# The spread of the inverse roots in the expand stage: three bf16 parts and one bf16 product in place of an fp32 product

## Chip, cores and metric

The kernel runs on one NeuronCore of a Trainium2 chip. The metric is the device time of one execution in microseconds (us). Its engines are called TensorE (PE: matrix products, PEld: loading of their stationary operand), VectorE (DVE), ScalarE (ACT), GpSimd (POOL) and SyncE (SP, which issues transfers). Each engine works through its own queue in order, and engines wait for each other on semaphores.

## What is computed

The program has two layers, each on `x` of shape 2 x 96 x 256 x 256 (fp32) after a group norm: attention in patches with a convolutional MLP, then a clustering layer. The change lies in the front part of that MLP, where `y` is the normed token and `acc` the sum of the attention's patches:

```python
x2 = acc * fh[None, None, :, None] * fw[None, None, None, :]
tok2 = x2.transpose(0, 2, 3, 1).reshape(b, h * w, c)
m = jnp.mean(tok2, axis=-1, keepdims=True)
v = jnp.var(tok2, axis=-1, keepdims=True)
y = (tok2 - m) / jnp.sqrt(v + EPS) * norm2_w + norm2_b
y = jax.nn.gelu(y @ fc1_w + fc1_b, approximate=False)      # 96 -> 192 channels
...                                                        # depthwise 5x5, second product, sum
```

So each pixel has one factor, `1 / sqrt(v + EPS)`, which multiplies its 96 channels.

## The kernel before

Six stages follow each other: statistics, first norm, attention, expand (`stage_expand`), convolution, contraction, and then the clustering layer. The expand stage makes the norm above, the product with `fc1_w` and the gelu, and writes the 192 hidden channels and the sum `u` of the input and the attended map to memory.

It runs over 64 steps (`CH`) of four image rows of both images, 2048 pixels, cut into four tiles of 512 (`T`). Channels lie on partitions. All tiles are double (`U = 2`). The work of one step t, spread over several steps of the queues:

- SyncE loads `xin` and `ain` (lines 950, 951; 768 KB each) for step t two steps ahead, and stores `hida` and `hidb` (lines 956, 959). The order on its queue is: loads of t + 2, stores of t - 1. A strip of 32 rows overlaps the next by four, so that one step in seven has its hidden rows stored to two places.
- VectorE makes `tin = xin * gain + ain` (line 1099, four times, two operands in SBUF).
- GpSimd makes `ut = xin + tin` (line 971, one instruction of 2048 columns) as soon as the fourth `tin` is there, and issues its store (line 973).
- TensorE takes the mean off (`centre`, line 1007, into `pc`), ScalarE squares (line 1054, into `sq`), TensorE sums the squares over channels (line 1023, into `pv`): tile s comes to rows 32 s to 32 s + 31, and all 32 rows are alike.
- ScalarE makes the inverse root as `exp(-0.5 * ln(pv + eps))` (lines 1062 and 1064, into `rstd`, 128 x 512 fp32). Ln and Exp need another table than Gelu, so line 1059 loads that table ahead of them and line 1065 loads Gelu's behind them.
- TensorE spreads row 32 s of `rstd` over 96 channels (`share`, line 1014, into `pr`). The stationary operand `sel` has ones in every 32nd row and zeros elsewhere. There are two calls of `share` in a step, each with two products in different rows of the array, and `pr` has two buffers.
- VectorE makes `yt = (tin + shift) * pr` (line 1107, four times, one operand in PSUM).
- TensorE multiplies by the weights (`hidden_a`, line 993, four products to 128 channels; `hidden_b`, line 1000, two pairs to 64), and ScalarE applies the gelu with bias (line 1049).

The order on TensorE's queue in step t is written out by hand: the four products of line 1023 for t; then twice: hidden_a (t - 1), centre (t + 1), hidden_a (t - 1), centre (t + 1), share (t), hidden_b (t - 1). VectorE's order is four `tin` of t + 1, then four `yt` of t. ScalarE's is: table, Ln, Exp (t), table, then gelu (t - 1) and square (t + 1) in turn.

Of the kernel before, what the change touches and what calls it, by code (L numbers as in the profile page):

```python
# [19 lines left out]
BF16 = mybir.dt.bfloat16  # L20
# [37 lines left out]
def constants():  # L58

    ident = np.eye(P, dtype=np.float32)  # L60
    groups = np.zeros((C, C), np.float32)
    for g in range(0, C, GROUP):
        groups[g:g + GROUP, g:g + GROUP] = 1.0 / GROUP
    centre = (np.eye(C) - np.full((C, C), 1.0 / C)).astype(np.float32)
    mean = np.full((C, C), 1.0 / C, np.float32)
    part, halves = np.arange(P), P // B // (C // GROUP)
    pairs = (part[:, None] // halves == part[None] // halves).astype(np.float32) / halves
    fold = (part[:, None] % (P // B) // halves == np.arange(C)[None] // GROUP).astype(np.float32) / halves
    batch = (part[:, None] // (P // B) == np.arange(B)[None]).astype(np.float32)
    odd = (np.arange(P)[:, None] // 32 % 2 == np.arange(2)[None]).astype(np.float32)  # L70
    sel = np.zeros((P, C), np.float32)
    sel[::32] = 1.0
    channel, feature = np.arange(P), np.arange(HD)
    same = (channel[:, None] // D1 == channel[None] // D1).astype(np.float32)
    headc = (feature[:, None] // D1 == np.arange(H1 * NC1)[None] // NC1).astype(np.float32)
    headc = np.ascontiguousarray(headc.reshape(HD // P, P, -1).transpose(1, 0, 2))
    first = np.broadcast_to(np.arange(NC1, 0, -1, dtype=np.float32), (P, 64, NC1)).copy()
    return dict(c_sel=sel, c_stack=np.tile(np.eye(32, dtype=np.float32), (P // 32, P // 32)), c_odd=odd, c_pairs=pairs, c_fold=fold, c_batch=batch, c_same=same, c_headc=headc, c_first=first, c_ident=ident, c_groups=groups, c_centre=centre, c_mean=mean)
# [11 lines left out]
def after(eng, s, per, t, k=0):  # L90

    v = t * per + k
    if not isinstance(v, int) or v > 0:
        eng.wait_ge(s, v)
# [783 lines left out]
def stage_expand(nc, e):  # L878
# [13 lines left out]
    with ExitStack() as ctx:  # L892
        def sb(name, shape, dt=F32):
            return ctx.enter_context(nc.sbuf_tensor(f"ex_{name}", shape, dt))

        def sem(name):
            return ctx.enter_context(nc.semaphore(f"ex_{name}"))
# [5 lines left out]
        hidb = sb("hidb", [P, U, PH, RT, B, PW])  # L903
        w1 = sb("w1", [C, MLP])
        w1n, w1c = sb("w1n", [C, MLP]), sb("w1c", [C, MLP])
        sel = sb("sel", [P, C])
        vecs = sb("vecs", [C, 2])
        fb = sb("fb", [P, 2])
        bias = sb("bias", [P, 2])
# [6 lines left out]
        loaded = [sem(f"loaded{m}") for m in range(U)]  # L916
        stored = [sem(f"stored{m}") for m in range(U)]
        u_out = [sem(f"u_out{m}") for m in range(U)]
        summed, joined, centred, squared, varied, logged, inverted, spread, normed, h_mm, h_act = (
            sem(n) for n in ("summed", "joined", "centred", "squared", "varied", "logged", "inverted", "spread", "normed", "h_mm", "h_act"))  # L920
        a = e.aps
# [14 lines left out]
        @block.sync  # L936
        def _(sp):
            for d, s in ((w1[:], a["L0_conv_fc1_w"]), (vecs[:, 0:1], column(a["L0_conv_norm2_w"])),
                         (vecs[:, 1:2], column(a["L0_conv_norm2_b"])), (fb[:, 0:1], column(a["L0_conv_fc1_b"][0:MA])),
                         (fb[0:MB, 1:2], column(a["L0_conv_fc1_b"][MA:MLP])), (fb[MB:P, 1:2], column(a["L0_conv_fc1_b"][MA:MLP])),  # L940
                         (sel[:], a["c_sel"])):
                sp.dma_start(d, s).then_inc(w_in, 16)

            for t in range(-U, CH + 1):
                m = t % U
                if 0 <= t + U < CH:
                    after(sp, summed, NT, t + 1)
                    after(sp, joined, 1, t + 1)
                    cols = slice((t + U) * HB, (t + U + 1) * HB)
                    sp.dma_start(xin[:, m, :].rearrange("c (b n) -> c b n", b=B), x4[:, :, cols]).then_inc(loaded[m], 16)  # L950
                    sp.dma_start(ain[:, m, :].rearrange("c (b n) -> c b n", b=B), a4[:, :, cols]).then_inc(loaded[m], 16)
                if 0 <= t - 1:
                    o = (m - 1) % U
                    after(sp, h_act, NH, t)
                    for k, r in places(t - 1):
                        sp.dma_start(hidden[0:MA, k, :, r * RUN:(r + RW) * RUN],
                                     hida[:, o].rearrange("c s r b w -> c s (r b w)")).then_inc(stored[o], 16)
                        for h in range(2):
                            sp.dma_start(hidden[MA:MLP, k, :, (r + RT * h) * RUN:(r + RT * h + RT) * RUN],
                                         hidb[h * MB:(h + 1) * MB, o].rearrange("c s r b w -> c s (r b w)")).then_inc(stored[o], 16)  # L960
            for m in range(U):
                sp.wait_ge(stored[m], issued(m, CH))
                sp.wait_ge(u_out[m], 16 * (CH // U))
# [12 lines left out]

        @block.tensor
        def _(pe):
            pe.wait_ge(prep, 3)
            for b in range(B):  # L980
                nc.tensor.matmul(pc[:, 0, b:b + 1], e.centre[:], e.shift0[:, b:b + 1], start=True, stop=True)
            nc.tensor.matmul(pc[:, 1, 0:MLP], e.centre[:], w1n[:], start=True, stop=True)
# [1 line left out]
            for h in range(2):  # L984
                mm = nc.tensor.matmul(pv[h * MB:(h + 1) * MB, 1:2], w1[:, MA:MLP], vecs[:, 1:2], start=True, stop=True)
            mm.then_inc(prep_mm, 1)
            pe.wait_ge(prep, 6)

            def hidden_a(t, o, s):
                k = s + s // 2  # L990
# [17 lines left out]

            def share(t, p):
                if p == 0:  # L1010
                    after(pe, inverted, 1, t, 1)
                after(pe, normed, NT, t, 2 * p)
                for s in (2 * p, 2 * p + 1):
                    mm = nc.tensor.matmul(pr[:, s % 2, :], sel[s * Q:(s + 1) * Q, :], rstd[s * Q:(s + 1) * Q, :], start=True, stop=True)  # L1014
                mm.then_inc(spread, 1)

            def step(t, m, has):
# [21 lines left out]

        @block.scalar  # L1040
        def _(act):
            act.wait_ge(prep, 6)

            def gelu(t, o, k):
                b, kind = divmod(k, 3)
                after(act, h_mm, NH, t, k + 1)
                src = ph[:, k % 2, :].rearrange("c (s r i) -> c s r i", s=PH, r=RT)
                dst = hidb[:, o, :, :, b, 1:1 + WB] if kind == 2 else hida[:, o, :, kind * RT:(kind + 1) * RT, b, 1:1 + WB]
                nc.scalar.activation(dst, src, ACT.Gelu, bias=bias[:, kind // 2:kind // 2 + 1]).then_inc(h_act, 1)

            def square(t, s):
                after(act, centred, NT, t, s + 1)
                after(act, varied, 1, t)
                nc.scalar.activation(sq[:, s, :], pc[:, s % 2, :], ACT.Square, bias=bc[:, s // 2:s // 2 + 1]).then_inc(squared, 1)

            def step(t, m, has):
                o = (m - 1) % U
                if has(t):
                    act.preload_act_table_set("natural_log_exp_and_others")
                    after(act, varied, 1, t, 1)  # L1060
                    after(act, spread, 2, t)
                    nc.scalar.activation(rstd[:], pv[:], ACT.Ln, bias=e.eps[:]).then_inc(logged, 1)
                    after(act, logged, 1, t, 1)
                    nc.scalar.activation(rstd[:], rstd[:], ACT.Exp, scale=-0.5).then_inc(inverted, 1)
                act.preload_act_table_set("gelu_and_others")
                if has(t - 1) and has(t - 3):
                    act.wait_ge(stored[o], issued(o, t - 2))
                for b in range(B):
                    for h in range(2):
                        if has(t - 1):  # L1070
                            gelu(t - 1, o, 3 * b + h)
                        if has(t + 1):
                            square(t + 1, 2 * b + h)
                    if has(t - 1):
                        gelu(t - 1, o, 3 * b + 2)
            for t in range(-1, CH + 1):
                step(t, t % U, lambda p: 0 <= p < CH)

        @block.vector
        def _(dve):  # L1080
            nc.vector.memset(hida[:], 0.0).then_inc(prep, 1)
            nc.vector.memset(hidb[:], 0.0).then_inc(prep, 1)
            dve.wait_ge(w_in, 16 * 7)
            nc.vector.tensor_scalar(w1n[:], w1[:], vecs[:, 0:1], None, ALU.mult).then_inc(prep, 1)
            dve.wait_ge(prep_mm, 1)
            nc.vector.tensor_copy(bc[:], pc[:, 0, 0:B]).then_inc(prep, 1)
            nc.vector.tensor_copy(w1c[:], pc[:, 1, 0:MLP]).then_inc(prep, 1)
            nc.vector.tensor_tensor(bias[:], pv[:, 0:2], fb[:], ALU.add).then_inc(prep, 1)
            dve.wait_ge(prep, 6)

            def step(t, m, has):
                n = (m + 1) % U
                if has(t + 1):
# [3 lines left out]
                    for s in range(NT):  # L1097
# [2 lines left out]
                            out=tin[:, n, sl], in0=xin[:, n, sl], scalar=e.gain0[:, s // 2:s // 2 + 1], in1=ain[:, n, sl],  # L1100
                            op0=ALU.mult, op1=ALU.add).then_inc(summed, 1)
                if has(t):
                    for s in range(NT):
                        after(dve, spread, 2, t, s // 2 + 1)
                        if s == 0:
# [794 lines left out]
```

## Time and profile before

| | |
|---|---|
| time, median of three runs | 8668.76 us (8653.19 to 8675.72) |
| the profiled execution's own time | 8654.24 us |
| its span, first to last instruction | 8652.7 us |
| busy share of the span | PE 90%, DVE 70%, ACT 58%, POOL 24% |
| granted TensorE clock, mean | 0.96 of full speed |

The profile is that of one execution. A row in order of time gives its start in us from the span's start, its length in us, the engine, the line of the kernel, the operation, what it writes and reads with shapes, and how many instructions were merged; in brackets stands the engine's idle time before it and what ended that. fp32 products stand as two instructions each. TensorE's granted clock is given as a share of 2.4 GHz, and has two levels, 1.00 and 0.50. Busy shares are means over stages that have different limits, so only the rows of the stage itself tell what a change in it is worth.

### The profile page before, as it was taken

Reading aid. Unit: us, or ns where it says so; the run is one execution under the profiler, and the core shown is the slowest. Engines: PE = TensorE matmul, PEld = TensorE weight load, DVE = VectorE, ACT = ScalarE, POOL = GpSimd, SP = SyncE. Lnnn points to the kernel's source line nnn. Section 1 sums busy time; section 2 is a strip of 40 time slices with the busy share of each in tenths; the row PEclk is TensorE's granted clock in tenths of the full one; section 3 lists DMA queues with packets and bytes.
Section 4 is the critical chain, followed back from the end, with each engine's and each line's share of the span. In section 5 each row is a group of like instructions: output and inputs, shape, how many; then the busy total and the mean of one; then the engine's idle time right before and its main releaser. Section 6 shows DMA issues by size and latency. Waiting matters only on the chain. (4 is left out here: it accounts for less than half of the span.)

```text
span 8652.7 us, 169308 instructions
## 1 busy us (share of the span) xinstructions
PE 7759.4 (90%) x49333; PEld 3819.5 (44%) x49333; DVE 6095.5 (70%) x12076; ACT 4991.5 (58%) x7652; POOL 2037.2 (24%) x2885
## 2 busy tenths in 40 slices
PE   2997999999999999997788979998886999979998
PEld 0333555555555555554222225553222444434444
DVE  6346888888888888886444446665454888868887
ACT  1995777777777777776676642222222444434443
POOL 0002444444444444444333322221000000000000
PEclk9997999999999999999999989999888999989999
DMA  7673334433444344431899989999998122112220
GB/s 272 202 211 103 113 113 126 128 113 114 122 129 116 113 117 129 121 114 64 265 286 271 278 243 311 308 309 289 300 304 239 29 58 58 44 44 58 58 58 29
DMA packets 1122689, 1376.95 MB, mean 159 GB/s; under 512 B 122498, under 2 KB 930626, under 8 KB 1103810
## 3 DMA queue, kind: packets, MB, share of 16 engines
q1 hardware_dynamic: 828592, 1049.24, 42.0%
q0 software_dynamic: 43984, 160.45, 6.7%
q10 hardware_dynamic: 250050, 166.55, 6.0%
q8 instruction: 22, 0.36, 0.0%
q14 instruction: 41, 0.34, 0.0%
HBM read 605.70 MB, written 483.26 MB: 126 GB/s over the span
## 5 line engine op out<-in xcount | busy, mean ns | idle before, releaser
L661 DVE TENSOR_REDUCE at_mx<-at_psS 128x2 f32<-128x512 f32 x2888 | 1920.5, 685 | 475.2 <-PE at_psS L484 443.3
L583 ACT ACTIVATE at_pr<-at_psT 128x1024 f32<-128x1024 f32 x1444 | 1441.8, 1027 | 88.0 <-PE at_psT L494 87.5
L484 PE MATMUL at_psS<-at_ks,at_qs 96*128 96x256 bf16 x5776 | 1121.4, 275 | 21.0 <-DVE at_mx L661 7.2
L494 PE MATMUL at_psT<-at_qs,at_ks 98*128 98x256 bf16 x5776 | 873.4, 273 | 15.0 <-ACT at_pr L583 1.4
L1202 PE MATMUL cv_ps<-cv_hin,cv_band 128*128 128x390 f32 x2304 | 775.7, 496 | 78.8 <-POOL cv_band L1190 70.6
L484 PEld LDWEIGHTS at_psS<-at_ks,at_qs 96*128 96x128 bf16 x5776 | 478.5, 98 | 825.4 <-DVE at_mx L661 393.2
L506 PE MATMUL at_psO<-at_pr,at_vs 128*32 128x256 f32 x11552 | 774.1, 385 | 0.0
L1240 DVE TENSOR_TENSOR cv_z<-cv_d,cv_hin 64x1152 f32<-64x1152 f32 x384 | 549.1, 1430 | 295.6 <-ACT cv_d L1219 289.6
L1630 ACT ACTIVATE cl_fsq<-cl_ps_p 128x512 f32<-128x512 f32 x512 | 303.6, 593 | 690.6 <-PE cl_ps_p L1503 690.5
L1319 PE MATMUL ct_ps<-ct_zin,ct_w 96*96 96x512 f32 x1024 | 540.0, 688 | 143.3 <-DMA ct_uin<-summed 141.6
L744 POOL CAST at_parts<-at_rest 128x512 f32 (+1 forms) x361 | 220.5, 611 | 1751.5 <-DVE at_rest L682 1734.1
L1202 PEld LDWEIGHTS cv_ps<-cv_hin,cv_band 128*128 128x128 f32 x2304 | 431.3, 190 | 424.2 <-issue 56.6
L1503 PE MATMUL cl_ps_p<-cl_g,cl_wft 97*128 97x512 f32 x1024 | 564.7, 634 | 48.0 <-ACT cl_g L1624 46.0
L494 PEld LDWEIGHTS at_psT<-at_qs,at_ks 98*128 98x128 bf16 x5776 | 529.4, 97 | 135.8 <-ACT at_pr L583 61.5
L1219 ACT ACTIVATE cv_d<-cv_ps,cv_bias 128x1170 f32<-128x1170 f32 x192 | 237.4, 1237 | 595.6 <-PE cv_ps L1202 583.7
L1503 PE MATMUL cl_ps_p<-cl_g,cl_wvt 97*128 97x512 f32 x1024 | 572.2, 642 | 0.8 <-DVE cl_fc L1705 0.5
L1107 DVE SCALAR_TENSOR_TENSOR ex_yt<-ex_tin,shift,ex_pr 96x512 f32<-96x512 f32 x256 | 264.3, 1110 | 404.7 <-PE ex_pr L1014 404.7
L1333 ACT ACTIVATE ct_uin<-ct_uin,ct_shift 96x1024 f32<-96x1024 f32 x128 | 140.0, 1140 | 537.1 <-DMA ct_uin<-summed 537.1
L971 POOL TENSOR_TENSOR ex_ut<-ex_xin,ex_tin 96x2048 f32<-96x2048 f32 x64 | 289.1, 4517 | 616.6 <-DVE ex_tin L1099 616.6
L746 POOL TENSOR_TENSOR at_parts<-at_rest,at_parts 128x512 f32 (+1 forms) x361 | 417.9, 1158 | 66.4 <-POOL at_parts L744 63.5
L541 PE MATMUL at_psM<-at_xw,at_wqk 97*128 97x512 f32 x722 | 391.9, 625 | 38.1 <-POOL at_xw L734 37.3
L506 PEld LDWEIGHTS at_psO<-at_pr,at_vs 128*32 128x32 f32 x11552 | 301.5, 109 | 278.6 <-issue 134.7
(217 smaller groups left out, 13514.7 us busy)
## 6 DMA issues: line engine op xcount, KB each, us to landing
at_qs<-at_parts SPq DMA_DIRECT2D x2166, 64.0 KB, 2.5
at_ks<-at_parts SPq DMA_DIRECT2D x2166, 64.0 KB, 2.5
cv_hin<-hidden SPq DMA_DIRECT2D x192, 594.0 KB, 5.2
hidden_sum<-cv_z ACTq DMA_DIRECT2D x192, 576.0 KB, 6.9
ct_zin<-hidden_sum SPq DMA_DIRECT2D x126, 768.0 KB, 22.9
hidden<-ex_hida SPq DMA_DIRECT2D x72, 1056.0 KB, 5.5
at_ys<-y_normed POOLq DMA_DIRECT2D x152, 384.0 KB, 6.7
stats_xin<-x SPq DMA_DIRECT2D x24, 2048.0 KB, 7.2
```

What stands on the lines that cost most here:

```text
L484: mm = nc.tensor.matmul(psS[:, u % 2, (h % 2) * TOK:(h % 2 + 1) * TOK], qs[0:KQ, m, h, b * TOK + nt * P:b * TOK + nt * P + P], ks[0:KQ, m, ...
L494: mm = nc.tensor.matmul(psT[:, u % 2, h % 2, kt * TOK:(kt + 1) * TOK], ks[0:KM, m, h, b * TOK + kt * P:b * TOK + kt * P + P], qs[0:KM, m, ...
L506: mm = nc.tensor.matmul(psO[h * VW:(h + 1) * VW, b * TOK:(b + 1) * TOK], vs[:, m, b * 2 + kt, h * VW:(h + 1) * VW], pr[:, 2 * b + h // 2, ...
L541: nc.tensor.matmul(psM[:], wqk[:], xw[:, n % 2, :], start=True, stop=True).then_inc(qk_mm, 1)
L583: nc.scalar.activation(pr[:, u].rearrange("p h k n -> p h (k n)"), psT[:, u % 2, :, :], ACT.Exp).then_inc(t_exp, 1)
L661: nc.vector.tensor_reduce(mx[:, 2 * hp:2 * hp + 2, b * 2 + nt], psS[:, u % 2, :].rearrange("p (h k) -> p h k", h=2), AX.X, ALU.max).then_i ...
L746: nc.gpsimd.tensor_tensor(part[:, 2, :], rest[:], part[:, 1, :], ALU.subtract).then_inc(qk_lo, 1)
L1202: mm = nc.tensor.matmul(ps[:, m % 2, j, 0:JN * NO].rearrange("p (k b o) -> p (k b) o", k=JN, b=B), band[:, m, sh].rearrange("p s r -> p (s ...
L1240: nc.vector.tensor_tensor(z[rows, m].rearrange("p k b w -> p (k b) w"), d[rows, m % 2].rearrange("p j (q o) -> p (j q) o", o=WB + 1)[:, :, ...
L1319: mm = nc.tensor.matmul(ps[:, s, :], w2[:, k, :], zin[:, m, k, :, s, :], start=(k == 0), stop=(k == G - 1))
L1503: nc.tensor.matmul(ps_p[:, u % 2, :], w[:, f * P:(f + 1) * P], g[:, m, h * T:(h + 1) * T], start=True, stop=True).then_inc(S["p_mm"], 1)
L1630: nc.scalar.activation(fsq[:, m, f, h * T:(h + 1) * T], ps_p[:, u % 2, :], ACT.Square).then_inc(S["f_sq"], 1)
```

## The change

The inverse root is split into three bf16 parts whose sum is exact, one part in each of the first three rows of a group of 32 (all rows of `rstd` in a group are alike). ScalarE copies `rstd` to bf16 (`rough`). VectorE then makes `left = rstd - rough` in rows 1 to 31 and `left = rstd` in row 0 of each group, by a factor of 0 or -1 for each partition; casts `left` to bf16 (`rough` again); and makes `thin = left - rough` from row 2 on and `thin = left` in rows 0 and 1, written as bf16. So row 0 holds the first part, row 1 the second, row 2 the third. The stationary operand is bf16 with ones in the first three rows of each group, and `share` is one bf16 product. `selb` holds the ones and the two columns of factors. TensorE's share and ScalarE's Ln wait for `thinned`, and `thin` waits until both shares of the step before are done.

```diff
+    sel = np.zeros((P, C + 2), np.float32)
+    sel[np.arange(P) % 32 < 3, :C] = 1.0
+    sel[np.arange(P) % 32 > 0, C] = -1.0
+    sel[np.arange(P) % 32 > 1, C + 1] = -1.0
...
-        sel = sb("sel", [P, C])
+        selb = sb("selb", [P, C + 2])
+        sel = ctx.enter_context(nc.sbuf_tensor("ex_sel", [P, C], BF16))
+        rough, thin = (ctx.enter_context(nc.sbuf_tensor(f"ex_{n}", [P, T], BF16)) for n in ("rough", "thin"))
+        left = sb("left", [P, T])
...
             def share(t, p):
                 if p == 0:
-                    after(pe, inverted, 1, t, 1)
+                    after(pe, thinned, 1, t, 1)
                 after(pe, normed, NT, t, 2 * p)
                 for s in (2 * p, 2 * p + 1):
-                    mm = nc.tensor.matmul(pr[:, s % 2, :], sel[s * Q:(s + 1) * Q, :], rstd[s * Q:(s + 1) * Q, :], start=True, stop=True)
+                    mm = nc.tensor.matmul(pr[:, s % 2, :], sel[s * Q:(s + 1) * Q, :], thin[s * Q:(s + 1) * Q, :], start=True, stop=True)
...
                     after(act, varied, 1, t, 1)
-                    after(act, spread, 2, t)
+                    after(act, thinned, 1, t)
                     nc.scalar.activation(rstd[:], pv[:], ACT.Ln, bias=e.eps[:]).then_inc(logged, 1)
                     after(act, logged, 1, t, 1)
                     nc.scalar.activation(rstd[:], rstd[:], ACT.Exp, scale=-0.5).then_inc(inverted, 1)
+                    after(act, inverted, 1, t, 1)
+                    nc.scalar.copy(rough[:], rstd[:]).then_inc(cast1, 1)
                 act.preload_act_table_set("gelu_and_others")
...
+            nc.vector.tensor_copy(sel[:], selb[:, 0:C]).then_inc(prep, 1)
...
                 if has(t):
+                    after(dve, cast1, 1, t, 1)
+                    nc.vector.scalar_tensor_tensor(out=left[:], in0=rough[:], scalar=selb[:, C:C + 1], in1=rstd[:],
+                                                   op0=ALU.mult, op1=ALU.add).then_inc(left1, 1)
+                    after(dve, left1, 1, t, 1)
+                    nc.vector.tensor_copy(rough[:], left[:]).then_inc(cast2, 1)
+                    after(dve, cast2, 1, t, 1)
+                    after(dve, spread, 2, t)
+                    nc.vector.scalar_tensor_tensor(out=thin[:], in0=rough[:], scalar=selb[:, C + 1:C + 2], in1=left[:],
+                                                   op0=ALU.mult, op1=ALU.add).then_inc(thinned, 1)
                     for s in range(NT):
```

The three operations stand on VectorE's queue behind the four `tin` of the next step and ahead of the step's own `yt`. Where the kernel waits for a count of preparations, the counts rise by one.

## Rows read from the trace of the kernel before

**Rows 1.** Lines 1062 and 971: count, duration ns min/median/max, first and last start.

```profile
L1062 ACT ACTIVATE ex_rstd<-ex_pv,eps x64: 687/687/688, 4149.5 to 5081.9; 128x512 f32<-128x512 f32 x64
...
L971 POOL TENSOR_TENSOR ex_ut<-ex_xin,ex_tin x64: 4491/4521/4533, 4143.8 to 5071.3; 96x2048 f32<-96x2048 f32 x64
```

**Rows 2.** Stretches of the expand stage: columns in the first line.

```profile
core 0: us, PE busy (x) PEld busy (x) DVE busy (x) ACT busy (x) POOL busy (x), PEclk, DMA share, GB/s
...
4260.00:4280.00 20.00, 17.62 (x61) 4.62 (x59) 8.95 (x10) 15.16 (x21) 5.18 (x2) 1.00 1.01 314
4280.00:4300.00 20.00, 14.85 (x41) 4.54 (x42) 8.00 (x10) 9.66 (x13) 5.16 (x2) 0.83 0.84 253
```

**Rows 3.** One step in order of time, all engines.

```profile
4608.34 1.10 PE L1014 MATMUL ex_pr<-ex_rstd,ex_sel 32*96 32x512 f32 x4
...
4609.49 2.06 DVE L1107 SCALAR_TENSOR_TENSOR ex_yt<-ex_tin,shift,ex_pr 96x512 f32<-96x512 f32 x2 [6.40 <-PE ex_pr L1014]
...
4610.38 1.06 PE L1023 MATMUL ex_pv<-ex_sq,mean 96*32 96x512 f32 x8
...
4611.21 1.28 ACT L1059 ACT_TABLE_LOAD   x1
...
4611.59 2.73 DVE L1099 SCALAR_TENSOR_TENSOR ex_tin<-ex_xin,gain,ex_ain 96x512 f32<-96x512 f32 x4
...
4613.23 0.63 ACT L1064 ACTIVATE ex_rstd<-ex_rstd 128x512 f32<-128x512 f32 x1
...
4614.42 4.52 POOL L971 TENSOR_TENSOR ex_ut<-ex_xin,ex_tin 96x2048 f32<-96x2048 f32 x1 [13.46 <-DVE ex_tin L1099]
...
4615.21 1.10 PE L1014 MATMUL ex_pr<-ex_rstd,ex_sel 32*96 32x512 f32 x4
4616.24 1.08 PE L1000 MATMUL ex_ph<-ex_yt,ex_w1c 96*64 96x512 f32 x4
...
4620.89 1.10 PE L1014 MATMUL ex_pr<-ex_rstd,ex_sel 32*96 32x512 f32 x4
```

**Rows 4.** Order of time: two places where VectorE overlaps GpSimd, two SBUF operands.

```profile
1109.88 2.49 POOL L800 TENSOR_TENSOR at_av<-at_av  x2 [0.29 <-POOL at_av L791]
...
1112.11 0.81 DVE L678 TENSOR_TENSOR at_rcp<-at_os,at_rcp 128x512 f32<-128x512 f32 x1 [0.17 <-ACT at_rcp L598]
...
4143.78 4.50 POOL L971 TENSOR_TENSOR ex_ut<-ex_xin,ex_tin 96x2048 f32<-96x2048 f32 x1 [33.78 <-DVE ex_tin L1099]
...
4146.70 2.12 DVE L1099 SCALAR_TENSOR_TENSOR ex_tin<-ex_xin,gain,ex_ain 96x512 f32<-96x512 f32 x1 [3.01 <-DMA ex_ain<-attended]
```

**Rows 5.** Lines 1099 and 678, same columns as rows 1.

```profile
L1099 DVE SCALAR_TENSOR_TENSOR ex_tin<-ex_xin,gain,ex_ain x256: 736/742/2125, 4141.0 to 5070.4; 96x512 f32<-96x512 f32 x128
...
L678 DVE TENSOR_TENSOR at_rcp<-at_os,at_rcp x361: 691/693/810, 762.6 to 4072.1; 128x512 f32<-128x512 f32 x181
```

**Rows 6.** Groups by line and shape: count, busy us, mean ns, idle before.

```profile
L604 ACT CAST at_parts<-at_psM 128x512 bf16<-128x512 f32 x361 | 211.6, 586 | 71.8 <-PE at_psM L541 60.7
...
L637 DVE CAST at_identb<-ident 128x128 bf16<-128x128 f32 x1 | 0.2, 158 | 0.0
```

**Rows 7.** Order of time, TensorE, part of a step at half clock.

```profile
4627.15 2.01 PE L1007 MATMUL ex_pc<-ex_tin,centre 96*96 96x512 f32 x2 [2.11 <-DVE ex_tin L1099]
...
4632.51 2.02 PE L1014 MATMUL ex_pr<-ex_rstd,ex_sel 32*96 32x512 f32 x4
4634.47 1.98 PE L1000 MATMUL ex_ph<-ex_yt,ex_w1c 96*64 96x512 f32 x4
4636.37 2.08 PE L993 MATMUL ex_ph<-ex_yt,ex_w1c 96*128 96x512 f32 x2
```

**Rows 8.** Two stretches of TensorE at half clock, columns as in rows 2.

```profile
6060.80:6067.60 6.80, 6.80 (x9) 2.21 (x10) 0.99 (x2) 1.97 (x2) 0.00 (x0) 0.50 1.05 271
...
4627.20:4640.80 13.60, 13.60 (x19) 4.02 (x20) 3.83 (x5) 5.25 (x8) 5.16 (x2) 0.50 0.87 260
```

**Rows 9.** Order of time, TensorE, contract stage: what precedes the first of these.

```profile
6060.69 8.78 PE L1319 MATMUL ct_ps<-ct_zin,ct_w 96*96 96x512 f32 x12 [2.92 <-DMA ct_uin<-summed]
```

More of the change, by code:

```diff
@@ L70, in constants @@
     odd = (np.arange(P)[:, None] // 32 % 2 == np.arange(2)[None]).astype(np.float32)
-    sel = np.zeros((P, C), np.float32)
-    sel[::32] = 1.0
+    sel = np.zeros((P, C + 2), np.float32)
+    sel[np.arange(P) % 32 < 3, :C] = 1.0
+    sel[np.arange(P) % 32 > 0, C] = -1.0
+    sel[np.arange(P) % 32 > 1, C + 1] = -1.0
     channel, feature = np.arange(P), np.arange(HD)
@@ L918, in stage_expand @@
         u_out = [sem(f"u_out{m}") for m in range(U)]
+        cast1, left1, cast2, thinned = (sem(n) for n in ("cast1", "left1", "cast2", "thinned"))
         summed, joined, centred, squared, varied, logged, inverted, spread, normed, h_mm, h_act = (
@@ L940, in _ @@
                          (fb[0:MB, 1:2], column(a["L0_conv_fc1_b"][MA:MLP])), (fb[MB:P, 1:2], column(a["L0_conv_fc1_b"][MA:MLP])),
-                         (sel[:], a["c_sel"])):
+                         (selb[:], a["c_sel"])):
                 sp.dma_start(d, s).then_inc(w_in, 16)
@@ L978, in _ @@
         def _(pe):
-            pe.wait_ge(prep, 3)
+            pe.wait_ge(prep, 4)
             for b in range(B):
@@ L986, in _ @@
             mm.then_inc(prep_mm, 1)
-            pe.wait_ge(prep, 6)
+            pe.wait_ge(prep, 7)
             def hidden_a(t, o, s):
@@ L1041, in _ @@
         def _(act):
-            act.wait_ge(prep, 6)
+            act.wait_ge(prep, 7)
             def gelu(t, o, k):
@@ L1088, in _ @@
             nc.vector.tensor_tensor(bias[:], pv[:, 0:2], fb[:], ALU.add).then_inc(prep, 1)
-            dve.wait_ge(prep, 6)
+            dve.wait_ge(prep, 7)
             def step(t, m, has):
```

## The prediction

> **What bounds the kernel now.** Only the expand stage is touched, so I read that stage alone: first its stretch and its slices, then one of its steps in order of time, then the rows that price what is added.
>
> The stage runs 64 steps. The Ln of line 1062 stands once in each, from 4149.5 to 5081.9 us [rows 1], so a step takes 932.4 / 63 = 14.8 us. In a slice of 20 us the DMA engines are busy all the time (1.01) while TensorE has its full clock [rows 2]: such steps are bound by transfers. In the next slice TensorE has 0.83 of its clock and the DMA share is 0.84 [rows 2]; there lies a step whose hidden rows are stored twice, one in seven, so that the next loads come late.
>
> One step that waits for no load shows the next bound [rows 3]. From one second share (line 1014, 4608.34) to the next (4620.89) is 12.55 us, and TensorE has no hole in it. The reader should see four things. The variance product (4610.38) is followed by two hidden_a and two centre products before the first share at 4615.21. Beside these ScalarE loads a table (4611.21) and runs Ln and Exp (until 4613.23 + 0.63 = 4613.86): the share's input is ready 1.35 us before its turn. VectorE makes the next step's four tin from 4611.59 to 4614.32. And GpSimd starts its sum ut 0.10 us later, at 4614.42, and works on it for 4.52 us, until 4618.94; it does so in all 64 steps [rows 1].
>
> **The change part by part.** *Share in bf16.* Removed: four fp32 products a step, in two pairs that start 1.03 us before what follows them (4615.21 to 4616.24 [rows 3]), 1.96 us at half clock [rows 7]. A pair stands as x4 instructions, two for each fp32 product. No row has a bf16 product of this width; one pass in place of this costs between a quarter (0.26 us, if each instruction is two passes) and a half (0.52 us). I take 0.30, near the quarter since the two products run side by side in different rows, and 0.5 at half clock. Gain: 0.73 us a pair, 1.46 us a step.
>
> *Copy on ScalarE.* One more pass over 128x512 with bf16 out: 586 ns by line 604 [rows 6], which reads PSUM; 630 ns by the Exp, which reads SBUF [rows 3]. Taken 0.59. It ends at 4613.86 + 0.03 + 0.59 = 4614.48, and VectorE sees it at about 4614.53. The gelu's table load behind it moves by 0.6 us, beside products that are in hand anyway.
>
> *Three operations on VectorE* (left, cast, thin), queued after the four tin and ahead of yt. left and thin are the operation of tin, two SBUF operands: 742 ns [rows 5]. The cast took 158 ns for 128 columns [rows 6], so for 512 between 0.30 us (were half of that a start-up and four columns as quick as two) and 0.63 us (four times 158); taken 0.40, nearer the low end since a start-up is in the 158. Alone, the three take 0.74 + 0.40 + 0.74 and two hand-overs of 0.05, so 1.98 us, and the first share would start at 4614.53 + 1.98 + 0.06 = 4616.57, 1.36 us later than now. That is about the 1.46 us that the two pairs give back: no change.
>
> *But they don't run alone.* left becomes ready at 4614.53, when ut has been running for 0.11 us. [Rows 4] show what a VectorE operation with two SBUF operands does beside a GpSimd operation that reads SBUF. A tin was issued at 4146.70, in the middle of a ut (4143.78 + 4.50 = 4148.28). It took 2.12 us, where the median is 0.742 [rows 5], and ended 0.54 us after ut. In the attend stage a product of line 678 was issued 0.26 us before the end of line 800's operations (1109.88 + 2.49 = 1112.37), took 0.81 us, where the median is 0.693 [rows 5], and ended 0.55 us after that end. The overlap was 1.58 us in one and 0.26 us in the other, and the remainder the same: the operation isn't slowed, it stands still until GpSimd is done. The expand stage has hardly a case now, since tin comes before ut and yt has one operand in PSUM.
>
> The Trainium skill, "SBUF — State Buffer", section "Who interferes with whom", has this as a rule: a VectorE instruction with two SBUF inputs and a GpSimd instruction that reads SBUF exclude each other, and the second to issue blocks until the first has finished. It speaks against this change, and the 2.12 us agree. By the same section a cast can block too, which no row here shows; with that, the order "left first" below would give 11.8 us in place of 11.4.
>
> So, counted from a step's second share as 0: the pair 0.30, then after 0.12 the two yt of 2.06 (both by [rows 3]), until 2.48. tin from 2.52 to 5.25. ut from 5.35 to 9.87. left until 9.87 + 0.55 = 10.42, cast until 10.87, thin, with no sum beside it, until 11.66, first share at 11.72. Then at full clock 0.30 for the pair and 4.65 from hidden_b (4616.24) to the second share (4620.89) [rows 3]: **16.67 us a step** in place of 12.55. TensorE's work runs out at 0.30 + (4615.21 - 4608.34 - 1.03) = 6.14, and it waits 5.6 us. Behind left on VectorE's queue stand yt, which needs the share, and the next tin, which comes after yt: nobody else waits.
>
> *The clock.* In the contract stage TensorE stood at half clock (0.50, that is 1.2 of 2.4 GHz) for 6.8 us after a wait of 2.92 us [rows 8, 9]; in this stage, after it had waited for a tin, for 13.6 us [rows 7, 8]. A wait of 5.6 us should bring that in every step, on the very stretch that sets the step, from the first share to the second. With all of that at half clock it takes 0.5 for the pair, 1.90 for hidden_b, 1.87 for the first hidden_a [rows 7] and 1.8 for each of the three products behind it (5.36 us for three like them from 4627.15 to 4632.51 [rows 7]), 9.67 in all: a step of 21.4 us. In [rows 7, 8] full clock was back at 4640.8, 4.4 us after the hidden_a that follows a hidden_b (4636.37). Here that makes 0.5 + 1.90 + 4.4 = 6.8 us at half clock, which do the work of 3.4: **a step of 16.67 + 3.4 = 20.07 us**.
>
> *Sum.* 63 x 20.07 = 1264 against 932.4: +332 us. Transfers hide under it: a step that they bind takes less than the mean of 14.8, and the second store of 1.6 MB, at the slice's 314 GB/s [rows 2], 5.2 us more, so at most 20.0. The late loads are in the 932.4 that is replaced, so they need no term. Preparation gains one small cast: nothing. The profiled execution took 8654.2 us (span 8652.7), 14.6 under the median of the three runs, 8668.8; on the median the sum is 8668.8 + 332 = **9001 us**.
>
> **The rivals.** *Blocked, but the clock holds.* 63 x 16.67 = 1050, +118: 8787 us. Against it: [rows 9], a shorter wait that cost the clock. For it: in the slice from 4260 TensorE was idle for 2.4 of 20 us and kept 1.00 [rows 2]. A clock that is back after half of the 6.8 us gives 18.4 us a step, 8896.
>
> *Left comes first.* The margin is 0.11 us, and where loads are late left is ready at once. Then ut waits for left (until 5.46 + 0.74 = 6.20), runs until 10.72, and thin stands until 11.27: share at 11.33, 63 x 0.39 = 25 us less, hardly another end.
>
> *No blocking*, since left has a bf16 operand, which no row shows in such an overlap, or since GpSimd is kept out until thin is done. Steps stay bound by transfers, 1.36 us against 1.46: 8650 to 8675 us.
>
> *Faster.* No blocking either, and half-clock stretches that gain. There centre, hidden_a and centre last 5.36 us [rows 7] from the first tin on, and the rest of tin with the chain 2.05 + 1.98 = 4.0, so the chain is covered and each pair gives 1.46 us net. In the nine steps after a double store that is 9 x 2.9 = 26 us; with the DMA share that is missing there (0.16 of 20 us, 3.2 us a step) up to 29: 8640 us. It decides as soon as thin is ready before the second centre ends, and [rows 4] say that it isn't.
>
> *bf16 gives nothing.* The pairs stay at 1.03: 63 x 1.46 = 92 us on top, 9093.
>
> **How the numbers follow.** Forecast, steps of 18.4 to 21.8 us, with the last rival and left first: 0.74. Blocked with a clock that mostly holds, 8780 to 8896: 0.12. No blocking: 0.10. Faster: 0.04. The range takes the first two: from 8787 to 9110 (half clock all through, 63 x 21.4 = 1348, +416, and the cast's upper bound, 63 x 0.23 = 14, and some for the spread of the runs). About 0.3% (26 us) is what a measurement of this kernel can tell from no change. Faster 0.04, same 0.10, slower 0.86.
>
> **What would show it.** In the changed trace: left of some 5 us in nearly every step, ending 0.55 us after ut; a share pair of about 0.3 us; TensorE idle for 5 to 6 us before the first share, released by thin; a granted clock well under 1.00 in every slice; Ln 20 us apart; the DMA share near 0.7, and tin without waits for loads. I am wrong if left takes 0.7 us beside a running ut, if thin ends before the second centre, or if the Ln stay some 14 us apart.

## The result, and the profile after

The changed kernel takes 9017.0 us (median of four runs, 9008.5 to 9032.2), the kernel before 8662.3 us beside it: a ratio of 1.0393, 95% interval 1.0367 to 1.0419. The profiled execution took 9014.8 us, 360.6 more than that of before. Nearly all of it lies in the expand stage: its Ln now stand from 4151.3 to 5442.2 us, 1290.9 us for 63 steps, 358.5 more than the stretch in [rows 1]. A step is 20.49 us in the mean.

One step of the changed kernel in order of time, and from 4639.51 on three rows of the next one; columns as in [rows 3]:

```profile
4612.70 0.41 PE L1020 MATMUL ex_pr<-ex_thin,ex_sel 32*96 32x512 bf16 x2
...
4613.04 1.08 PE L1006 MATMUL ex_ph<-ex_yt,ex_w1c 96*64 96x512 f32 x4
4613.15 2.07 DVE L1125 SCALAR_TENSOR_TENSOR ex_yt<-ex_tin,shift,ex_pr 96x512 f32<-96x512 f32 x2 [6.12 <-PE ex_pr L1020]
...
4615.05 1.13 PE L999 MATMUL ex_ph<-ex_yt,ex_w1c 96*128 96x512 f32 x2
4615.26 2.73 DVE L1108 SCALAR_TENSOR_TENSOR ex_tin<-ex_xin,gain,ex_ain 96x512 f32<-96x512 f32 x4
...
4616.90 0.63 ACT L1070 ACTIVATE ex_rstd<-ex_rstd 128x512 f32<-128x512 f32 x1
...
4617.56 0.62 ACT L1072 CAST ex_rough<-ex_rstd 128x512 bf16<-128x512 f32 x1
...
4618.09 4.49 POOL L977 TENSOR_TENSOR ex_ut<-ex_xin,ex_tin 96x2048 f32<-96x2048 f32 x1 [15.03 <-DVE ex_tin L1108]
...
4618.21 4.92 DVE L1113 SCALAR_TENSOR_TENSOR ex_left<-ex_rough,ex_selb,ex_rstd 128x512 f32<-128x512 bf16 x1 [0.21 <-ACT ex_rough L1072]
...
4623.16 0.60 DVE L1116 CAST ex_rough<-ex_left 128x512 bf16<-128x512 f32 x1
4623.89 0.75 DVE L1119 SCALAR_TENSOR_TENSOR ex_thin<-ex_rough,ex_selb,ex_left 128x512 bf16<-128x512 bf16 x1
...
4624.69 0.66 PE L1020 MATMUL ex_pr<-ex_thin,ex_sel 32*96 32x512 bf16 x2 [5.74 <-DVE ex_thin L1119]
...
4625.28 1.98 PE L1006 MATMUL ex_ph<-ex_yt,ex_w1c 96*64 96x512 f32 x4
...
4627.19 2.08 PE L999 MATMUL ex_ph<-ex_yt,ex_w1c 96*128 96x512 f32 x2
...
4633.18 0.41 PE L1020 MATMUL ex_pr<-ex_thin,ex_sel 32*96 32x512 bf16 x2
...
4639.51 0.74 DVE L1113 SCALAR_TENSOR_TENSOR ex_left<-ex_rough,ex_selb,ex_rstd 128x512 f32<-128x512 bf16 x1
...
4639.68 4.93 POOL L977 TENSOR_TENSOR ex_ut<-ex_xin,ex_tin 96x2048 f32<-96x2048 f32 x1 [16.14 <-DVE ex_tin L1108]
...
4640.28 4.61 DVE L1116 CAST ex_rough<-ex_left 128x512 bf16<-128x512 f32 x1
```

These rows answer to [rows 3]. GpSimd's sum starts at 4618.09, left is released by ScalarE's copy 0.12 us later and ends at 4623.13, which is 0.55 us after the sum (4618.09 + 4.49 = 4622.58). cast and thin follow, and TensorE, which had stood for 5.74 us, is released by thin at 4624.69. hidden_b then takes 1.98 us and hidden_a 2.08, where they took 1.08 and 1.13 before the wait (4613.04, 4615.05). From one second share (4612.70) to the next (4633.18) it is 20.48 us.

The added operations and the Ln in the changed kernel, columns as in [rows 1]:

```profile
L1068 ACT ACTIVATE ex_rstd<-ex_pv,eps x64: 687/687/688, 4151.3 to 5442.2; 128x512 f32<-128x512 f32 x64
...
L1072 ACT CAST ex_rough<-ex_rstd x64: 617/618/621, 4152.6 to 5443.6; 128x512 bf16<-128x512 f32 x64
...
L1113 DVE SCALAR_TENSOR_TENSOR ex_left<-ex_rough,ex_selb,ex_rstd x64: 741/4914/4936, 4153.3 to 5444.3; 128x512 f32<-128x512 bf16 x64
...
L1116 DVE CAST ex_rough<-ex_left x64: 426/596/4617, 4157.7 to 5445.1; 128x512 bf16<-128x512 f32 x64
...
L1119 DVE SCALAR_TENSOR_TENSOR ex_thin<-ex_rough,ex_selb,ex_left x64: 750/751/753, 4158.4 to 5445.5; 128x512 bf16<-128x512 bf16 x64
```

left has a median of 4914 ns and a least value of 741: the same operation, held in 54 of the 64 steps. In nine of the others it came ahead of the sum, and in the last step there is no sum beside it. The median of tin, with its two fp32 operands, is 742 [rows 5].

The whole stretch, and the half-clock part of the step above, columns as in [rows 2]:

```profile
4149.00:5442.00 1293.00, 932.60 (x2263) 274.32 (x2263) 822.07 (x693) 695.25 (x941) 329.79 (x128) 0.75 0.68 201
...
4624.80:4631.70 6.90, 6.90 (x12) 2.17 (x13) 2.02 (x2) 2.07 (x3) 0.00 (x0) 0.50 0.98 277
```

Over the stage TensorE had 0.75 of its clock, and the DMA engines were busy for 0.68 of the time; the slice from 4260 us in [rows 2] had 1.00 and 1.01. Transfers cost little here any more: tin still waited for a load ten times in the stage, 17.2 us in all, where it had waited 48 times and 107.5 us in the kernel before. In the step above TensorE stood at 0.50 for the 6.9 us from the first share on.

### The profile page after: what moved, and what is told of

It is laid out like the page before. It is cut to its first block and busy times, and to the rows that moved or that the text cites. A ratio compares the mean times of both kernels' runs of the same rounds, so it can differ in the third digit from the quotient of the medians.

```text
span 9013.3 us, 169178 instructions
## 1 busy us (share of the span) xinstructions
PE 7869.8 (87%) x49077; PEld 3857.9 (43%) x49077; DVE 6485.1 (72%) x12269; ACT 5026.2 (56%) x7716; POOL 2034.5 (23%) x2885
```

## The experiments

**The sum after thin.** GpSimd waits until the chain is done; nothing else changes.

```diff
                 after(pool, summed, NT, t, NT)
+                after(pool, thinned, 1, t)
```

> The changed kernel, with one wait more: GpSimd's sum ut of step t + 1 waits until thin of step t is done, so that left, cast and thin run with no sum beside them. If the sum's hold on the operands is the cause, left falls from 4.9 to 0.74 us, the cast stays at 0.4 to 0.6, thin at 0.75, the first share starts some 1.4 us after the second centre in place of 5.7, and a step is bound by transfers again as before the change: 13.5 to 14.8 us in place of 20.5, 8640 to 8680 us in all. If the operations are slow by themselves (the bf16 operand, the factors by partition), left stays near 4.9 us and the time at 9017 or above, since the sum now comes later still.

Measured: 8702.9 us against 8673.9, a ratio of 1.0031 (1.0015 to 1.0048). So nearly all of the loss is gone, with the same operations on the same data, when the sum doesn't run beside them. It isn't all gone, though: the time is 23 us above the range that was expected. Order of time in this run:

```profile
4589.84 0.42 PE L1021 MATMUL ex_pr<-ex_thin,ex_sel 32*96 32x512 bf16 x2 [1.39 <-DVE ex_thin L1120]
...
4591.27 2.08 PE L1000 MATMUL ex_ph<-ex_yt,ex_w1c 96*128 96x512 f32 x2
...
4598.17 0.42 PE L1021 MATMUL ex_pr<-ex_thin,ex_sel 32*96 32x512 bf16 x2
...
4603.68 0.75 DVE L1114 SCALAR_TENSOR_TENSOR ex_left<-ex_rough,ex_selb,ex_rstd 128x512 f32<-128x512 bf16 x1 [0.20 <-ACT ex_rough L1073]
...
4604.47 0.43 DVE L1117 CAST ex_rough<-ex_left 128x512 bf16<-128x512 f32 x1
...
4605.02 0.75 DVE L1120 SCALAR_TENSOR_TENSOR ex_thin<-ex_rough,ex_selb,ex_left 128x512 bf16<-128x512 bf16 x1
...
4605.83 0.41 PE L1021 MATMUL ex_pr<-ex_thin,ex_sel 32*96 32x512 bf16 x2 [1.40 <-DVE ex_thin L1120]
4605.92 4.52 POOL L978 TENSOR_TENSOR ex_ut<-ex_xin,ex_tin 96x2048 f32<-96x2048 f32 x1 [10.53 <-issue]
...
4610.82 0.41 PE L1021 MATMUL ex_pr<-ex_thin,ex_sel 32*96 32x512 bf16 x2
```

left, cast and thin take 0.75, 0.43 and 0.75 us, and the sum starts behind them. TensorE waits for thin for 1.40 us in place of 5.74. But the hidden_a at 4591.27 takes 2.08 us, which is half clock, after a wait of 1.39 us. The stage as a whole, in this run and, for comparison, in the kernel before:

```profile
4150.00:5135.00 985.00, 851.68 (x2259) 253.56 (x2256) 551.19 (x692) 694.11 (x940) 325.93 (x126) 0.84 0.89 264
...
4149.50:5081.90 932.40, 832.01 (x2507) 239.08 (x2507) 431.18 (x502) 657.73 (x878) 325.97 (x126) 0.94 0.93 279
```

The granted clock is 0.84, against 0.94 in the kernel before. From the first share at 4589.84 to that at 4605.83 it is 15.99 us; between the second shares at 4598.17 and 4610.82, at full clock, 12.65. Of the 51 steps in which TensorE waited over 1 us for thin, 15 kept full clock up to the second share (4.98 us from share to share); in the other 36 this took 6.68 us or more. The prediction had left the clock out of this case.

**The roots in PSUM.** The order and the sum stay as in the change. Exp writes back into the tile of the variances, and left lies in PSUM, so that no VectorE operation of the chain has two operands in SBUF.

```diff
-        left = sb("left", [P, T])
+        left = ctx.enter_context(nc.psum_tensor("ex_left", [P, T], F32))
...
-                    after(pe, logged, 1, t)
+                    after(pe, thinned, 1, t)
...
-                    nc.scalar.activation(rstd[:], rstd[:], ACT.Exp, scale=-0.5).then_inc(inverted, 1)
+                    nc.scalar.activation(pv[:], rstd[:], ACT.Exp, scale=-0.5).then_inc(inverted, 1)
...
-                    nc.scalar.copy(rough[:], rstd[:]).then_inc(cast1, 1)
+                    nc.scalar.copy(rough[:], pv[:]).then_inc(cast1, 1)
...
-                    nc.vector.scalar_tensor_tensor(out=left[:], in0=rough[:], scalar=selb[:, C:C + 1], in1=rstd[:],
+                    nc.vector.scalar_tensor_tensor(out=left[:], in0=rough[:], scalar=selb[:, C:C + 1], in1=pv[:],
```

> The changed kernel, with the same operations in the same order and the sum where it was: Exp writes the inverse roots back into the PSUM tile of the variances, and left is a PSUM tile, so that left and thin each have one operand in SBUF and one in PSUM, and the cast reads PSUM. If it is the second SBUF operand that makes VectorE stand still beside a running sum, left takes about 0.7 us while ut runs, and the time is that of the unblocked chain, 8640 to 8690 us. If any VectorE operation behind ut stands still, or the wait is for something else in the chain, left stays near 4.9 us and the time near 9017.

Measured: 8730.1 us, a ratio of 1.0054 (1.0034 to 1.0073). Order of time:

```profile
4592.65 4.50 POOL L977 TENSOR_TENSOR ex_ut<-ex_xin,ex_tin 96x2048 f32<-96x2048 f32 x1 [9.08 <-DVE ex_tin L1108]
...
4592.71 0.76 DVE L1113 SCALAR_TENSOR_TENSOR ex_left<-ex_rough,ex_selb,ex_pv 128x512 f32<-128x512 bf16 x1 [0.15 <-ACT ex_rough L1072]
4593.50 0.69 DVE L1116 CAST ex_rough<-ex_left 128x512 bf16<-128x512 f32 x1
...
4594.32 0.75 DVE L1119 SCALAR_TENSOR_TENSOR ex_thin<-ex_rough,ex_selb,ex_left 128x512 bf16<-128x512 bf16 x1
...
4595.12 0.41 PE L1020 MATMUL ex_pr<-ex_thin,ex_sel 32*96 32x512 bf16 x2 [1.61 <-DVE ex_thin L1119]
```

left starts 0.06 us after the sum and takes 0.76 us beside it; the cast and thin aren't held either, and left takes 0.74 to 0.76 us in all 64 steps. With the first run this settles the cause of the held left: not the operation, not bf16, not the place on the queue, but its two operands in SBUF while GpSimd reads SBUF. That left writes to PSUM here is not what frees it: thin writes to SBUF, with one operand there, and isn't held beside the sum either. Two operands aren't the only case, though. The last row of the changed kernel's step above is a cast with its one operand and its result in SBUF, held for 4.61 us; here, from PSUM, it runs beside the sum. The time is 40 us above the range expected: the cast from PSUM takes 0.69 us, TensorE's wait is 1.61 us, and the clock goes down here too, to 0.83 over the stage.

**The wait filled.** The changed kernel, still held, with products in TensorE's wait whose result nobody reads.

```diff
+        pd = ctx.enter_context(nc.psum_tensor("ex_pd", [C, T], F32))
...
+                    if has(t + 1) and has(t) and b == 0:
+                        for _ in range(6):
+                            nc.tensor.matmul(pd[:], e.centre[:], tin[:, n, 0:T], start=True, stop=True)
                     if has(t):
                         share(t, b)
```

> The changed kernel, with six more fp32 products (centre times the first tin, into a spare PSUM tile that nobody reads) on TensorE ahead of the first share, some 5.1 us of work in its wait of 5.7 us at full clock. Left stays blocked. If the half clock after the wait costs what the prediction says (a step of 20.07 against 16.67), the clock stays near 1.00 and a step falls from 20.5 to about 17.0 us: 9017 - 63 x 3.5 = 8797 us. If the clock is no part of the loss, the time stays at 9017 or rises.

Measured: 8841.1 us, a ratio of 1.0186 (1.0159 to 1.0214); so the changed kernel is 176 us faster with more work on TensorE (9017.0 - 8841.1). Order of time, then the stage:

```profile
4606.34 4.50 POOL L978 TENSOR_TENSOR ex_ut<-ex_xin,ex_tin 96x2048 f32<-96x2048 f32 x1 [11.54 <-DVE ex_tin L1112]
...
4606.45 4.94 DVE L1117 SCALAR_TENSOR_TENSOR ex_left<-ex_rough,ex_selb,ex_rstd 128x512 f32<-128x512 bf16 x1 [0.20 <-ACT ex_rough L1076]
4607.04 5.31 PE L1043 MATMUL ex_pd<-ex_tin,centre 96*96 96x512 f32 x12
...
4612.94 0.41 PE L1021 MATMUL ex_pr<-ex_thin,ex_sel 32*96 32x512 bf16 x2 [0.59 <-DVE ex_thin L1123]
...
4617.93 0.41 PE L1021 MATMUL ex_pr<-ex_thin,ex_sel 32*96 32x512 bf16 x2
```

```profile
4146.00:5268.00 1122.00, 1050.08 (x3014) 341.34 (x3011) 821.72 (x691) 694.48 (x940) 328.76 (x126) 0.98 0.79 232
```

left still takes 4.94 us, and the sum still starts 0.11 us ahead of it. But the added products fill 5.31 us, 0.59 us of wait is left, and the stage has 0.98 of its clock. A step that waits for no load takes 17.0 us, as expected; from the first share to the second it is 4617.93 - 4612.94 = 4.99 us, against 4633.18 - 4624.69 = 8.49 in the changed kernel. The time is 44 us above the one expected, since with such short steps the loads behind a double store come late again: the eight steps behind one took 21.8 to 25.1 us, 56 us more in all than eight of 17.0.

**The share in fp32.** Copy, left, cast and thin stay and are waited for, but the product is the old one.

```diff
-    sel[np.arange(P) % 32 < 3, :C] = 1.0
+    sel[np.arange(P) % 32 < 1, :C] = 1.0
...
-                    mm = nc.tensor.matmul(pr[:, s % 2, :], sel[s * Q:(s + 1) * Q, :], thin[s * Q:(s + 1) * Q, :], start=True, stop=True)
+                    mm = nc.tensor.matmul(pr[:, s % 2, :], selb[s * Q:(s + 1) * Q, 0:C], rstd[s * Q:(s + 1) * Q, :], start=True, stop=True)
...
                     after(act, thinned, 1, t)
+                    after(act, spread, 2, t)
```

> The changed kernel, with the share's product in fp32 from the unsplit roots as before the change, while copy, left, cast and thin stay and the share still waits for thin: what the bf16 product gives by itself. By the prediction's 0.73 us a pair at full clock and 1.46 at half clock, one pair of each in a step, the step is 2.2 us longer than 20.5 less what the clock gives back: 63 x 1.5 to 63 x 2.2, so 9110 to 9155 us. If the product is worth nothing here, 9017.

Measured: 9170.5 us, a ratio of 1.0559 (1.0532 to 1.0586). Its Ln:

```profile
L1069 ACT ACTIVATE ex_rstd<-ex_pv,eps x64: 687/687/687, 4150.4 to 5595.6; 128x512 f32<-128x512 f32 x64
```

1445.2 us for 63 steps, 154.3 more than in the changed kernel, 2.45 us a step. So the bf16 product does what it was made for, and a little more than expected (the upper end was 9155 us): without it the change would have cost 9170.5 - 9017.0 = 154 us more.

**The late sum, and one product in the wait.** The sum after thin, as in the first of these experiments, and one product of the filler in the wait that was left. Shown is the filler's product.

```diff
+                    if has(t + 1) and has(t) and b == 0:
+                        nc.tensor.matmul(pd[:], e.centre[:], tin[:, n, 0:T], start=True, stop=True)
                     if has(t):
                         share(t, b)
```

> The run with the sum after thin (8703 us against 8674 before) plus one fp32 product into a spare PSUM tile ahead of the first share, 0.9 us of work in the wait of 1.39 us that was left there. If the 29 us that this run lost to the kernel before are TensorE's clock, which falls after that wait in about every second step (steps of 12.64 us with it, 14.34 and 15.99 without), the clock stays up, steps that no load holds take 12.6 to 12.8 us and the rest are bound by transfers at some 13.5: 8650 to 8680 us. If the clock is not the cause, the product is 0.9 us of pure work in a wait: 8703 stays.

Measured: 8645.2 us against 8662.2, a ratio of 0.9981 (0.9968 to 0.9994). The stage:

```profile
4148.00:5080.00 932.00, 820.26 (x2360) 249.68 (x2358) 544.85 (x686) 694.79 (x935) 321.84 (x125) 0.91 0.94 278
```

One of its steps, TensorE from share to share:

```profile
4436.09 0.41 PE L1022 MATMUL ex_pr<-ex_thin,ex_sel 32*96 32x512 bf16 x2 [0.55 <-DVE ex_thin L1123]
...
4441.07 0.41 PE L1022 MATMUL ex_pr<-ex_thin,ex_sel 32*96 32x512 bf16 x2
```

The wait for thin is 0.55 us, and from the first share to the second it is 4.98 us, full clock; it is 4.98 or 4.99 in all steps but the first and the last. The stage's clock is at 0.91 in place of 0.84, though TensorE has one product more in each step, and the 29 us are gone. So they were the clock's. This version, with all three parts, is faster than the changed kernel; against the one before the 0.2% only just clear their interval. Transfers are most of what is left: the DMA engines are busy for 0.94 of the time, and tin waits for loads 40 times, 101 us in all.

**Two parts in place of three.** With the late sum; one VectorE operation makes both rows, and the third part of the root is left out.

```diff
-    sel[np.arange(P) % 32 < 3, :C] = 1.0
+    sel[np.arange(P) % 32 < 2, :C] = 1.0
...
-                    nc.vector.scalar_tensor_tensor(out=left[:], in0=rough[:], scalar=selb[:, C:C + 1], in1=rstd[:],
-                                                   op0=ALU.mult, op1=ALU.add).then_inc(left1, 1)
-                    after(dve, left1, 1, t, 1)
-                    nc.vector.tensor_copy(rough[:], left[:]).then_inc(cast2, 1)
-                    after(dve, cast2, 1, t, 1)
                     after(dve, spread, 2, t)
-                    nc.vector.scalar_tensor_tensor(out=thin[:], in0=rough[:], scalar=selb[:, C + 1:C + 2], in1=left[:],
+                    nc.vector.scalar_tensor_tensor(out=thin[:], in0=rough[:], scalar=selb[:, C:C + 1], in1=rstd[:],
                                                    op0=ALU.mult, op1=ALU.add).then_inc(thinned, 1)
```

> The run with the sum after thin, and two bf16 parts in place of three (16 bits of the root, not 24): one VectorE operation makes both rows, so left and the cast are gone. Left out: the third part. The chain is shorter by 0.75 + 0.43 us and its hand-overs, the wait before the first share falls from 1.39 us to about 0.2, and the step at full clock to 12.64 - 1.25 = 11.4 us. Transfers then bind nearly every step at some 13.4 to 13.5 us: 8630 to 8665 us, at or a little below the kernel before, if transfers are what bounds the stage; 8560 to 8600 if a step's products were (63 x 1.25 us less than before).

Measured: 8654.9 us against 8662.2, a ratio of 0.9988 (0.9975 to 1.0002): no difference that can be told. A step at full clock took 12.3 us (4657.97 - 4645.65 between two Ln), not 11.4. Order of time:

```profile
4648.59 0.41 PE L1021 MATMUL ex_pr<-ex_thin,ex_sel 32*96 32x512 bf16 x2 [0.16 <-DVE ex_thin L1115]
...
4649.72 1.08 PE L1007 MATMUL ex_ph<-ex_yt,ex_w1c 96*64 96x512 f32 x4 [0.71 <-ACT ex_hida L1056]
```

The wait for thin is down to 0.16 us, but now hidden_b waits 0.71 us for a gelu: ScalarE's copy has moved the table load, and all that is behind it, by 0.6 us. And a shorter step only waits longer for its loads: tin waits 113 us for them in this stage, against 70 in the run with the sum after thin. The time came out as expected, the length of the step didn't.

**Two parts, held.** The same, and the sum where the change has it.

```diff
                 after(pool, summed, NT, t, NT)
-                after(pool, thinned, 1, t)
```

> The changed kernel with two parts, and the sum where the change has it. Left out: the third part. If one operation with two SBUF operands is enough to be held, the single thin takes 4.9 us, ending 0.55 us after ut, and the first share comes 1.2 to 1.4 us earlier than in the changed kernel: 20.5 - 1.3 = 19.2 us a step, 8930 to 8960 us. If the loss came from the length of the chain, it is gone with left and the cast: near 8660.

Measured: 8904.5 us against 8662.2, a ratio of 1.0285 (1.0251 to 1.0319). Order of time:

```profile
4599.97 4.48 POOL L977 TENSOR_TENSOR ex_ut<-ex_xin,ex_tin 96x2048 f32<-96x2048 f32 x1 [7.80 <-DVE ex_tin L1108]
...
4600.18 4.83 DVE L1114 SCALAR_TENSOR_TENSOR ex_thin<-ex_rough,ex_selb,ex_rstd 128x512 bf16<-128x512 bf16 x1 [0.30 <-ACT ex_rough L1072]
...
4605.06 0.66 PE L1020 MATMUL ex_pr<-ex_thin,ex_sel 32*96 32x512 bf16 x2 [4.22 <-DVE ex_thin L1114]
...
4614.04 0.41 PE L1020 MATMUL ex_pr<-ex_thin,ex_sel 32*96 32x512 bf16 x2
```

One operation is enough: thin, alone in the chain, takes 4.83 us and ends 0.56 us after the sum. The gain of 112 us against the changed kernel has two parts. The chain behind the sum is shorter (a wait of 4.22 us in place of 5.74), though the half clock takes some of that back: from the first share to the second it is 8.98 us in this step (4614.04 - 4605.06), and 8.49 in that of the changed kernel. And in twelve steps thin came ahead of the sum and TensorE had no wait for it; these took 16.8 us in the mean. The time is 26 us below the range that was expected, but the four runs lie between 8874 and 8946 us.

## Why the prediction came out as it did

The prediction was 9001 us in a range of 8787 to 9110, and the change cost 355 us on the medians, where 332 were forecast. By its steps:

*What bounds a step, and which wait takes its place.* As forecast: left held until 0.55 us after the sum, in 54 of 64 steps; TensorE's wait 5.74 us (5.6); first share 11.99 us after the second share (4624.69 - 4612.70; 11.72). The runs with the late sum and with the roots in PSUM show the cause by two different ways of taking it away. (The figures in brackets are the forecast's.)

*The clock.* 6.9 us at half clock (6.8), and the run with the filled wait shows what they cost: 3.5 us a step between the two shares (8.49 - 4.99), where 3.4 were forecast. That 6.8 came so near is in part luck: it took the way back to full clock from a single place [rows 7, 8], and this length isn't fixed. In the changed kernel the stretch between the shares, 8.2 to 8.5 us in most steps, goes from 7.95 to 9.47 around late loads, and with two parts, held, it is longer (8.98) after a shorter wait (4.22).

*Terms that were mis-sized.* The step above is 0.41 us longer than 20.07 (20.48). The cast took 0.60 us, not 0.40, and thin started 0.13 us behind it, not 0.05: that is the 0.27 us by which the first share comes later than forecast. The estimate of the cast fits the 0.43 us of the run with the late sum; in the changed kernel it takes some 0.60 wherever it runs beside GpSimd's issue of the sum's store, and 0.43 in the last step, where it doesn't. That the issue is the reason is not shown beyond that. The stretch from the first share to the second took 8.49 us in place of 8.35 (0.30 + 4.65 + 3.4); in it the pair took 0.59 us at half clock (4624.69 to 4625.28), not 0.50. At full clock a pair took 0.34 (4612.70 to 4613.04), not 0.30. The copy took 0.62, not 0.59, which costs nothing while left stands until the sum's end.

*"bf16 gives nothing".* This rival was priced at 92 us (1.46 a step). The run with the fp32 share took 154, 2.45 a step: the first pair of a step runs at half clock, where it lasts 1.95 us in fp32 and 0.59 in bf16, and the stretch between the shares grows to 9.4 to 11.0 us.

*A step that failed: "Alone, the three take 1.98 us ... no change", and the rival "no blocking" at 8650 to 8675 us.* The run with the late sum is that rival, and took 8703, the one with the roots in PSUM 8730. The 1.36 us by which the first share comes later were there (1.40), and at full clock the pairs gave nearly all of it back: 12.65 us from share to share, where the terms give 12.45 (12.55 + 1.36 - 1.46). But a wait of that length costs the clock in most of the steps that have it (36 of 51), which the prediction had priced for the long wait alone. One product in the wait takes that cost away.

*"Beside products that are in hand anyway".* That the gelu's table load moves by 0.6 us for nothing holds only while the wait for thin is longer. The run with two parts and the late sum shows it as a wait of hidden_b, 0.71 us.

*"Transfers hide under it".* At 20.5 us a step they nearly do; the sign "tin without waits for loads" failed, with ten such waits and 17.2 us. At 17 us (the filled wait) they no longer do behind a double store, so that the rival "blocked, but the clock holds" was priced 54 us too low (8787 against 8841).

*Two slips in its sums.* 1.6 MB at 314 GB/s is 5.1 us, not 5.2, and the first share of the order left first stands at 11.33 in its own sum, not at 11.4. Neither moves the forecast.

*Left first.* In nine steps, such as the one from 4639.51 on, whose loads were late, left came first, as that rival has it, and took 0.74 us. But then the cast was held, for 4.61 us, and not thin, so that the first share came at 4645.83, 1.22 us after the sum's end (4639.68 + 4.93), where the working by rows had 0.61. The Trainium skill ("SBUF — State Buffer", "Who interferes with whom") counts a cast among the operations that can be held, and this trace agrees.

## What to carry to other kernels

Before an operation is put on VectorE's queue, look at what GpSimd does at that time: a VectorE operation that had two operands in SBUF, or was a cast from SBUF to SBUF, and that started behind GpSimd's sum, which reads SBUF, stood here for the whole rest of that sum, however short it was itself. Move the GpSimd work behind it, or keep an operand in PSUM. And a chain that only just misses its consumer on TensorE can cost more than the gap, where the gap comes in every step: price the clock for the short wait too.

## What the runs showed of the hardware

A cast from fp32 to bf16 in SBUF (128x512) took 0.43 us alone, 0.60 us beside GpSimd's issue of a store, and 4.61 us when the sum had started between left and it, in all nine such steps; and the sum that let left go first took 4.93 us in place of 4.49. After waits of 1.1 to 1.4 us for thin TensorE ran part of the step at half clock in 36 of 51 steps; with 0.59 us left of the wait it kept 0.98 of its clock over the stage.
